# Moving the third tile's first products, and half of the second's retained values, into the first tile's gated layer

### What is the reference?

```
n = layernorm(x);  q = n Wq' + bq;  k = n Wk' + bk;  v = n Wv'
scores = (q k') * D          # D[i, j] = 0.96875^(i - j) for i >= j, else 0
x = x + layernorm(scores v)
n = layernorm(x)
h = silu(s1 * (n w1')) * (s2 * (n w2'))     # 128 -> 512, ternary weights
h = gelu(sh1 * (h h1'));  h = gelu(sh2 * (h h2'))   # 512 -> 512, exact gelu
x = x + layernorm(s3 * (h w3'))             # 512 -> 128
```

### What does the change do?

In the part ahead of the steps, TensorE multiplies two chunks of the second tile's retained values ahead of the first tile's `x2` transposes and the other two behind them, where three warming products stood; `values` of the second tile moves from behind the first tile's fourth gated quarter to between the second and the third. The third tile's transposes, outer products and queries come out of `first_body` into and behind the gated quarters, with other banks (`THIRD_BANKS`). GpSimd instead of ScalarE normalizes the third tile's input, ahead of the `ha_lo` subtractions; the last two weight roundings move behind them. In `first_body`, the third tile's scores, retained values and values move forward, and VectorE, ScalarE and GpSimd get orders to match, among them a wait of GpSimd for `x2` ahead of a subtraction, and `x_stats` of the fourth tile ahead of the gates instead of between them.

```diff
--- before.py
+++ after.py
@@ -198,6 +198,9 @@
         ps_ffn = ps_att[0]
         SECOND_BANKS = dict(x=ps_h[1], y=ps_h[0], outer=ps_z[1][1], scores=ps_h[1], r=ps_att[0], attn=ps_att[1])
+        THIRD_BANKS = dict(x=ps_z[0][1], y=ps_z[0][1], outer=ps_z[0][0], scores=ps_z[1][1], r=ps_att[0], attn=ps_att[1])
         def count_chain(tile, upto=None):
             q, b = tile
@@ -210,7 +213,8 @@
             return isinstance(tile[0], int) and tile[0] == 0
         def att_bank(tile, stage):
-            return (SECOND_BANKS if is_number(tile, 1) else STEADY_BANKS)[stage]
+            banks = SECOND_BANKS if is_number(tile, 1) else THIRD_BANKS if is_number(tile, 2) else STEADY_BANKS
+            return banks[stage]
         def attn_bank(tile, c):
             return HALF_ATTN[c // 2] if is_number(tile, 0) else att_bank(tile, "attn")
@@ -340,6 +344,8 @@
                 gelu_low(tile, 0, 1)
                 gelu_low(tile, 1, 1)
                 inverse_root(ahead1, 2)
+                wait(pool, x2_done, count(ahead1))
                 gelu_low(tile, 2, 1)
                 inverse_root(after(ahead2), 0)
                 gelu_low(tile, 0, 2)
@@ -400,13 +406,21 @@
             w_rounded(1, range(4))
             inverse_root(t0, 2)
             wait(pool, x2_done, count(t0))
-            w_rounded(2, range(2))
-            inverse_root((1, 0), 0)
-            w_rounded(2, range(2, 4))
-            w_rounded(3, (0,))
+            w_rounded(2, range(3))
+            t2 = (1, 0)
+            inverse_root(t2, 0)
+            wait(pool, ln_rstd[0], count(t2))
+            wait(pool, r_ps, count(t0))
+            for c in range(CHUNKS):
+                last = nc.gpsimd.tensor_scalar(xs[0][:, c, 0:P - 1], x_in[0][:, c, 0:P - 1], mean_var[:, 0, c, 0:1],
+                                               rstd[:, 0, c:c + 1], ALU.subtract, ALU.mult)
+            last.then_inc(xs_done, 1)
             for m in range(K - 1):
                 pool.wait_ge(ha_hi_done, m + 1)
                 nc.gpsimd.tensor_tensor(ha_lo[:, m, :], h_a[m % 2][:], ha_hi[:, m, :].bitcast(F32), ALU.subtract).then_inc(ha_lo_done, 1)
+            w_rounded(2, (3,))
+            w_rounded(3, (0,))
             steps(first_body, body, without_attention, last_body, pool.Fori)
             pool.wait_ge(last_stats, 4)
             nc.gpsimd.tensor_tensor(rstd[:, 3, :], var_eps[:, 3, :], neg_half[:], ALU.pow).then_inc(last_rstd, 1)
@@ -415,7 +429,8 @@
         def _(act):
             def xs_normed(tile):
                 q, b = tile
-                wait(act, xs_bias, count(tile) - 2)
+                wait(act, xs_bias, count(tile) - 3)
                 wait(act, r_ps, count((q - 1, b)))
                 for c in range(CHUNKS):
                     last = nc.scalar.activation(xs[b][:, c, 0:P - 1], x_in[b][:, c, 0:P - 1], ACT.Identity,
@@ -485,13 +500,9 @@
             def first_body(tile):
                 ahead1, ahead2 = after(tile), after(after(tile))
-                gelu(tile, 0, 1)
-                xs_normed(ahead2)
-                gelu(tile, 1, 1)
-                gelu(tile, 2, 1)
-                xsT_copied(ahead2)
-                gelu(tile, 3, 1)
-                y_copied(ahead2)
+                for m in range(K):
+                    gelu(tile, m, 1)
+                r_copied(ahead2)
                 x2T_rounded(ahead1)
                 tanh_half(ahead1, 0)
                 tanh_half(ahead1, 1)
@@ -499,7 +510,6 @@
                 gelu(tile, 0, 2)
                 silu_rounded(ahead1, 1)
                 tanh_half(ahead1, 2)
-                r_copied(ahead2)
                 silu_rounded(ahead1, 2)
                 gelu(tile, 1, 2)
                 tanh_half(ahead1, 3)
@@ -627,15 +637,17 @@
             act.wait_ge(half_s1_done, 1)
             first_x2T(0)
             first_x2T(1)
+            r_copied(t1)
             tanh_half(t0, 0)
             tanh_half(t0, 1)
             silu_rounded(t0, 0)
             tanh_half(t0, 2)
+            xsT_copied((1, 0))
             silu_rounded(t0, 1)
-            r_copied(t1)
             tanh_half(t0, 3)
             silu_rounded(t0, 2)
             silu_rounded(t0, 3)
+            y_copied((1, 0))
             steps(first_body, body, without_attention, last_body, act.Fori)
             for h in range(2):
                 act.wait_ge(w3_ps, TILES + h)
@@ -664,11 +676,14 @@
             def lo_part(out, full, hi, done):
                 nc.vector.tensor_tensor(out, full, hi.bitcast(F32), sub).then_inc(done, 1)
-            def x_stats(tile):
+            def x_token_stats(tile):
                 q, b = tile
                 wait(dve, x_loaded[b], (q + b) * 16)
                 token_stats(tile, 0, lambda c: x_in[b][:, c, :])
+            def x_stats(tile):
+                x_token_stats(tile)
                 variances(tile, 0)
             def xs_normed(tile):
@@ -770,16 +785,18 @@
             def first_body(tile):
                 ahead1, ahead2 = after(tile), after(after(tile))
                 attn_stats(ahead1)
+                state_chain(ahead2)
                 residual1(ahead1)
                 x1_stats(ahead1)
+                scores_masked(ahead2)
                 x2_normed(ahead1)
-                state_chain(ahead2)
+                gelu_low(tile, K - 1, 1)
                 x2T_low(ahead1)
-                scores_masked(ahead2)
-                gelu_low(tile, K - 1, 1)
+                dve.wait_ge(xs_done, count(ahead2))
+                x_stats(after(ahead2))
                 silu_gate(ahead1, 0)
                 silu_times(ahead1, 0)
-                x_stats(after(ahead2))
                 silu_gate(ahead1, 1)
                 silu_times(ahead1, 1)
                 ha_low(ahead1, 0)
@@ -932,17 +949,16 @@
             scores_masked(t1)
             dve.wait_ge(ln_rstd[2], 1)
             half_normed(lambda c: x2[:, c, :], lambda c: x1[0][:, c, :], 2, x2_half)
+            x_token_stats((1, 0))
             for h in range(2):
                 dve.wait_ge(x2T_hi_half[h], 1)
                 last = nc.vector.tensor_tensor(x2T_lo[:, half(h)], HALF_X2[h][:, half(h)], x2T_hi[:, half(h)].bitcast(F32), sub)
             last.then_inc(x2T_lo_done, 1)
-            x_stats((1, 0))
+            variances((1, 0), 0)
             dve.wait_ge(silu_s_done, 1)
             for m in range(K):
                 silu_gate(t0, m)
                 silu_times(t0, m)
-                if m == 0:
-                    xs_scaled_mean((1, 0))
             dve.wait_ge(ha_lo_done, K - 1)
             ha_low(t0, K - 1)
@@ -983,7 +999,9 @@
             def xs_transposed(tile):
                 wait(pe, xs_done, count(tile))
-                if not first_sequence(tile):
+                if is_number(tile, 2):
+                    wait(pe, silu_done, 1)
+                elif not first_sequence(tile):
                     wait(pe, r_done, count(before(tile)))
                 transpose4(att_bank(tile, "x"), lambda c: xs[tile[1]][:, c, :]).then_inc(xsT_ps, 1)
@@ -992,7 +1010,9 @@
                 nc.tensor.matmul(att_bank(tile, "y")[:], a[:], xsT[:], start=True, stop=True).then_inc(y_ps, 1)
             def outer_products(tile):
-                if not first_sequence(tile):
+                if is_number(tile, 2):
+                    wait(pe, gate_done, 1)
+                elif not first_sequence(tile):
                     wait(pe, x1_done, count(before(tile)))
                 for c in range(CHUNKS - tile[1]):
                     x_c = xs[tile[1]][:, c, :]
@@ -1001,28 +1021,31 @@
             def score_blocks(tile):
                 wait(pe, y_done, count(tile))
-                if not first_sequence(tile):
+                if is_number(tile, 2):
+                    wait(pe, silu_done, K)
+                elif not first_sequence(tile):
                     wait(pe, state_done, count_chain(tile))
                 for c in range(CHUNKS):
                     last = nc.tensor.matmul(att_bank(tile, "scores")[:, chunk(c)], xsT[:, chunk(c)], y[:, chunk(c)], start=True, stop=True)
                 last.then_inc(scores_ps, 1)
-            def retained(tile):
+            def retained(tile, chunks=range(CHUNKS)):
                 wait(pe, scores_done, count(tile))
                 wait(pe, state_done, count_chain(tile))
                 if not first_sequence(tile):
                     wait(pe, ffn_n_done, count(before(before(before(tile)))))
-                for c in range(CHUNKS):
+                for c in chunks:
                     out = att_bank(tile, "r")[:, chunk(c)]
                     first = tile[1] == 0 and c == 0
                     last = nc.tensor.matmul(out, xs[tile[1]][:, c, :], scores[:, chunk(c)], start=True, stop=first)
                     if not first:
                         last = nc.tensor.matmul(out, state[tile[1]][:, c, :], y[:, chunk(c)], start=False, stop=True)
-                last.then_inc(r_ps, 1)
+                if CHUNKS - 1 in chunks:
+                    last.then_inc(r_ps, 1)
```

(24 more changed lines are left out.)

### What does the profiler show before the change?

One profiled execution on the slowest core, in us unless ns is written; L12 is line 12 of the kernel. 1 busy time (PEld: TensorE's weight loads), 2 busy tenths in 40 slices (PEclk: granted clock), 3 DMA queues, 4 the chain that ended last, 5 costly groups with the idle time before them and its releaser, 6 DMA issues.

```text
span 457.8 us, 7945 instructions
## 1 busy us (share of the span) xinstructions
PE 438.4 (96%) x2298; PEld 367.0 (80%) x2298; DVE 360.7 (79%) x1075; ACT 329.2 (72%) x597; POOL 216.3 (47%) x194
## 2 busy tenths in 40 slices
PE   7698999999999999999999999999999999999893
PEld 6576878888888888888888888888888888887682
DVE  5777897978879797888878787887878787887525
ACT  3557488677877877787787778778777778767662
POOL 2565154354726435472643547264454635344442
PEclk9979999999999999999999999999999999999998
DMA  8200000201010020101001010100101010100101
GB/s 290 90 1 24 1 24 1 69 4 46 24 47 23 3 66 0 46 23 46 23 23 45 0 46 23 46 23 33 36 0 46 25 47 1 47 0 1 47 0 49
DMA packets 20262, 15.88 MB, mean 35 GB/s; under 512 B 1040, under 2 KB 17808, under 8 KB 19984
## 3 DMA queue, kind: packets, MB, share of 16 engines
q1 hardware_dynamic: 19664, 15.21, 10.1%
q10 hardware_dynamic: 576, 0.41, 0.4%
HBM read 7.48 MB, written 4.19 MB: 26 GB/s over the span
## 4 chain that ended last, share of the span: by engine, by line
PE 86%; DVE 5%; ACT 3%; issue 2%; POOL 2%; DMA 1%; POOLq 0%; DVEq 0%; ACTq 0%
PE ps_h L1050 46%; PE ps_z L1050 18%; PE ps_att L1007 3%; PE ps_att L1018 3%; PE ps_att L1028 3%; PE ps_z L981 2%; PE ps_att L1020 2%; PE ps_z L992 2%; PE ps_att L999 2%; PE ps_att L981 1%; PE ps_z L1038 1%; DVE gate L737 1%; DVE h_a L745 1%; POOL rstd L315 1%; DVE ha_lo L665 1%
## 5 line engine op out<-in xcount | busy, mean ns | idle before, releaser
L482 ACT ACTIVATE h_g<-ps_h,scales 128x512 f32<-128x512 f32 x127 | 87.2, 687 | 54.5 <-PE ps_h L1050 54.1
L321 POOL TENSOR_TENSOR hc_lo<-h_g,hc_hi 128x512 fp32r<-128x512 f32 x47 | 60.5, 1287 | 99.1 <-ACT hc_hi L484 71.2
L1050 PE MATMUL ps_h<-hb_hi,w_hi 128*128 128x512 f32 (+1 forms) x256 | 101.9, 398 | 1.7 <-ACT hc_hi L484 1.7
L1050 PE MATMUL ps_h<-ha_lo,w_hi 128*128 128x512 f32 x256 | 100.5, 393 | 1.4 <-DVE ha_lo L665 0.8
L1050 PE MATMUL ps_h<-ha_hi,w_hi 128*128 128x512 f32 x256 | 101.6, 397 | 0.0
L1050 PE MATMUL ps_h<-hb_lo,w_hi 128*128 128x512 f32 (+1 forms) x256 | 99.4, 389 | 0.0
L315 POOL TENSOR_TENSOR rstd<-var_eps,neg_half 128x4 f32<-128x4 f32 x63 | 63.7, 1011 | 43.3 <-DVE var_eps L662 40.0
L665 DVE TENSOR_TENSOR ha_lo<-h_a,ha_hi 128x512 fp32r<-128x512 f32 x61 | 54.1, 887 | 18.3 <-ACT ha_hi L470 18.3
L321 POOL TENSOR_TENSOR hb_lo<-h_g,hb_hi 128x512 fp32r<-128x512 f32 x48 | 61.7, 1286 | 11.7 <-ACT hb_hi L484 11.7
L470 ACT ACTIVATE ha_hi<-h_a 128x512 fp32r<-128x512 f32 x64 | 40.6, 635 | 27.8 <-DVE h_a L745 27.8
L464 ACT ACTIVATE tanh_z<-ps_z,half_s 128x512 f32<-128x512 f32 x63 | 43.4, 689 | 20.4 <-PE ps_z L1050 20.4
(11 more groups left out here) (169 smaller groups left out, 757.2 us busy)
## 6 DMA issues: line engine op xcount, KB each, us to landing
x_in<-in_x SPq DMA_DIRECT2D x15, 256.0 KB, 2.8
x_late<-x SPq DMA_DIRECT2D x15, 256.0 KB, 2.4
out<-result SPq DMA_DIRECT2D x15, 256.0 KB, 2.6
w_raw<-in_ffn_w SPq DMA_DIRECT2D x2, 1024.0 KB, 8.7
w_raw<-in_ffn_w SPq DMA_DIRECT2D x1, 512.0 KB, 5.8
x_in<-in_x SPq DMA_DIRECT2D x2, 128.0 KB, 3.0
w_raw<-in_ffn_w SPq DMA_DIRECT2D x1, 256.0 KB, 9.9
out<-result SPq DMA_DIRECT2D x2, 128.0 KB, 2.6
```

Of the source, the lines that this page charges most:

```text
L321: nc.gpsimd.tensor_tensor(lo[:, m, :], h_g[m][:], hi[:, m, :].bitcast(F32), ALU.subtract).then_inc(lo_done, 1)
L482: nc.scalar.activation(h_g[m][:], ps_h[m % 2][:], ACT.Gelu, scale=s_m).then_inc(done, 1)
L1050: return nc.tensor.matmul(out, w, half if exact else half.bitcast(F32), start=start, stop=stop)
```

### What were the times without the change?

| | before |
|---|---|
| median of three runs | 459.73 us (459.55 to 459.77) |
| the profiled execution: its time / its span | 459.58 us / 457.8 us |
| PE (TensorE matmul) busy | 438.4 us, 96% |
| PEld (weight load) busy | 367.0 us, 80% |
| DVE (VectorE) busy | 360.7 us, 79% |
| ACT (ScalarE) busy | 329.2 us, 72% |
| POOL (GpSimd) busy | 216.3 us, 47% |
| PE busy in 60 to 140 us / 140 to 220 us | 79.52 / 80.00 us |
| PE busy in 20 to 60 us, with the granted clock | 36.08 of 40 us, 0.91 |
| mean granted clock of TensorE over the span | 0.989 |

### What happened to the run time?

Change in run time: -0.26%.

| | before | changed |
|---|---|---|
| median of ten runs each, same chip | 459.71 us (458.90 to 460.38) | 458.46 us (458.01 to 458.77) |
| ratio to the kernel before, 95% interval | | 0.9974 (0.9965 to 0.9982) |
| the profiled execution: its time / its span | 459.58 / 457.8 us | 458.15 / 456.4 us |
| mean granted clock, profiled execution | 0.989 | 0.996 |
| mean granted clock, the changed kernel's nine other executions | | 0.990 to 0.994 |

A forecast was written before the change was run, and what follows sets the result against it. TensorE has no gap from about 64 us, so only savings before that count. Gains of 0 to 0.5, about 0.8 and some 1.9 us were summed to 2.7 us: 457.0 us, 8 times in 10 between 454.8 and 459.0 us.

The forecast's parts named there:

- the first tile's gated layer: Ahead of the steps: the layer starts about 1.3 us later, VectorE's gates end about the same time, gaining 0 to 0.5 us.
- between the two layers: First step, ahead of the second tile's gated layer: waits of 0.7 and 0.6 us mostly go, gaining about 0.8 us.
- the second tile's stretch: From 46.65 to 62.92 us: TensorE loses products, 1.7 us of VectorE's statistics move into a wait; some 1.9 us is kept.
- The slow way named in the forecast: Gated quarters: GpSimd's four normalizing instructions take a microsecond each, transposes stop TensorE, subtractions slip, clock low longer: 461.2 us.
- The clock: TensorE ahead of the steps: half speed from about 21 us again, full clock back a little earlier than about 28 us.
- The forecast for a full clock: If TensorE's clock stays full instead of falling at about 21 us, the kernel takes about 454.9 us.
- The reason given: 46.65 to 62.92 us: TensorE loses 1.5 us retained values and 0.9 us values; VectorE's 1.7 us statistics move into a wait.
- The measure of the forecast: Row at 62.92 us, last low part of the second tile's first hidden product: its gain is the kernel's gain.

### Why the kernel became faster by less than half of what was forecast

The forecast added up three parts: nothing from the first tile's gated layer, 0.8 us between the two layers, and 1.9 us from the second tile's stretch. The first and the third were each about half a microsecond short. Two traces of the changed kernel bear on this; TensorE kept its full clock around 21 us in the first, and in the second the clock fell there, as it had in the kernel before. The comparisons below use the second unless they say otherwise.

**The main cause of the gain** is VectorE's order in the first step (`first_body`). Between the second tile's first gate and its last low part (the last subtraction that the first hidden product waits for) VectorE had one pause of 0.70 us and no other above 0.2, and the change takes 1.7 us of statistics on the fourth tile out of that run and puts them into the time in which VectorE waits for the first gate. The stretch from the second tile's first gated product to its first complete hidden product went from 16.27 to 14.85 us. With the statistics alone put back between the gates the kernel took 459.53 us, ratio 1.0002 to the kernel before: the gain was gone. VectorE's last subtraction then ended 16.23 us after the first gated product, and 16.22 us before the change. TensorE came another 0.8 us later, after a longer wait and a fall of the clock, so that run loses somewhat more than the order is worth.

**The first gated layer** was to end at about the same time, 0 to 0.5 us earlier, the moved products at half clock paying for what they save later. In the second trace it ended 0.47 us later (14.45 us from the normalizing of x2 to the last low part of the first hidden product, 13.98 before). This is the step that failed. The forecast counted the moved products and the clock, and put GpSimd's normalizing of the third tile only among the ways to slower. That takes 3.23 us (0.81 for each of four instructions). The third tile's transposes wait for it, and so does GpSimd's first subtraction of a low part, which comes behind it on the engine; it held TensorE for 1.25 and VectorE for 1.14 us. With one of the four instructions left in, and the clock at half as before, the layer took 13.48 us: 0.50 less than before the change, which is what the forecast had allowed. The kernel took 456.37 us, ratio 0.9936 to the kernel before beside it, where the whole change has 0.9974. So the moved products and the clock by themselves gave what was forecast (the first gated product came 0.92 us later against the normalizing of x2, 1.3 forecast), and the rest of the normalizing took back 0.97 us. The slow way named in the forecast was half true: the mechanism was there, its price about a microsecond and not enough to make the kernel slower.

GpSimd is slow at this operation. VectorE normalizes four blocks of this shape in 1.11 us in the trace before, ScalarE in 1.64; GpSimd's 3.23 us are 2.9 times VectorE's. No run gave the third tile's normalizing to another engine, so what that would have gained is not shown. The Trainium skill (GPSIMD Engine Reference, section "4.1 Engine selection") sends elementwise work on a tile to VectorE and calls GpSimd about twice as slow for two-input operations, roughly at line rate for one-input ones; here the measurement decides, and 127 columns with a mean and a factor per partition took 2.9 times as long.

**The clock** was to fall at about 21 us as before and to come back a little earlier. In the second trace it came back at about 24.8 us, 27.9 before. Of seven traces with the changed kernel's work ahead of 21 us, it fell in three and stayed full in four. Where it stayed, the layer took 13.3 us, 0.7 less than before the change at half clock; no trace shows the kernel before at full clock there. Where it fell, the layer took 14.45 us with the changed kernel, and 14.58 us in a run that computed the third tile's variances earlier: no wait for the normalizing was left in that one, but the clock was at half until 27.6 us. The forecast for a full clock, 4.8 us under the kernel before, was too low a time: with products of the identity put where TensorE stands idle ahead of this layer, so that the clock stayed full, the kernel took 456.94 us, 2.0 under the kernel before on the same chip (458.97), because GpSimd's normalizing then set the end of the layer, and TensorE waited 1.5 us for it. With these products and one normalizing instruction of four it took 455.87 us, 3.1 us under it: about the gain that the change could have had, an estimate, as three quarters of the normalizing are missing from it.

**Between the two layers**, from the first tile's hidden product to the second tile's first gated one, 0.8 us was forecast and 0.79 measured (11.24 to 10.45 us). By the traces ScalarE's normalizing is out of the way and the state chain lies in VectorE's wait; no run undid these alone.

**The second tile's stretch** was to give 1.9 us and gave 1.42. This term was too large: it exceeds the 1.7 us of statistics that left VectorE's run, and VectorE's time from the first gate to the end of the last low part fell by 1.46 us (14.29 to 12.83), as it now waits 0.32 us for ScalarE's rounding ahead of its second subtraction. The reason given was half right: TensorE's 2.4 us of retained values and values were named beside VectorE's statistics. With those products put back, and TensorE kept busy where they had stood, the stretch was 15.08 us and the ratio 0.9974, as with the change. The lighter load was worth 0.23 us; most of the rest became waits of TensorE, 1.1 us for `hc_hi` (ScalarE's rounding of the first tile's second hidden layer) and 0.5 us for the last subtraction.

The three stretches of the second trace add up to 1.74 us of gain (-0.47 + 0.79 + 1.42), the spans of that trace and of the one before differ by 1.9 us, and the medians by 1.25 us. The measure of the forecast, the last low part of the second tile's first hidden product, came 1.58 us earlier (62.92 to 61.34 us), as the normalizing of x2 had begun 0.16 us later; VectorE's last result ended 1.44 us earlier (454.35 to 452.91 us). The rest of the 1.9 us lies behind that result: the span ended 3.0 us after it instead of 3.45. What stays open is 0.1 us between these two rows, and 0.2 us between the last result and the medians; the ten executions of each kernel spread by 1.5 us before and 0.8 us after the change.

### What carries over to other kernels?

When the engine that seems to bound a stretch has its load cut, look for the engine that runs almost without a pause from the first wait to the last in the same stretch: there the order of its instructions sets the length, and moving a block of side work into its first wait gains most of what it lasts (1.42 of 1.7 us here). Work that is moved to an idle engine must be priced by that engine's rows and by its place in the chain; three microseconds on an idle GpSimd between two waits are not free. And a product that is moved away can leave idle time behind that costs by the clock: with 2.4 us of products put in another place the gain of 1.2 us was gone, and it was back when other products filled the idle time.

### What did the runs show of the hardware?

With the third tile's retained values and values taken out from around a transpose, TensorE stood idle for 1.09 and 1.89 us, and the clock was at half from about 44.6 us, in the second of these idle times, to 51.5 us, in the middle of otherwise dense work. The kernel's time rose from the ratio 0.9974 to 1.0000; with eleven products of the identity in the gaps the ratio was 0.9974 again. With the fourth tile's statistics put back between the second tile's gates, one wait of 2.36 us, which ended at 57.21 us, was followed by half clock (0.51 from 58 to 60 us).

The same instruction stream does not always meet the fall. The changed kernel kept the full clock around 21 us in one trace and lost it in the other; of seven traces with the same work ahead of that point it fell in three. The Trainium skill (TensorE: Matmul & The Clock Gate, section "Part 1: The HAM clock gate (the 'warmup' mystery)") says that the monitor of TensorE's activity runs freely and does not start with the kernel, so that the point of the transition varies; the traces are in line with that, though the first input also came at different times in the two of the changed kernel (its second half was used at 5.04 and 4.66 us).

GpSimd's instruction of 128x127 with a mean and a factor per partition took 0.81 us, its rounding of 128x512 with constants 0.59 us (1.78 us for three): four times the columns in less time.
